# Moving the shares and gated inputs of a scan's last block from GpSimd to VectorE, and the order of the rank products on TensorE

### Which function is being tuned?

```python
# layer 2: gated scan over time
forget_gate = sigmoid(x @ W_f.T + b_f)
input_gate  = sigmoid(x @ W_i.T + b_i)
gate_sum    = forget_gate + input_gate + EPS
forget_norm = forget_gate / gate_sum
input_norm  = input_gate / gate_sum
new_info    = input_norm * (x @ W_h.T + b_h)
log_cumprod = cumsum(log(forget_norm + EPS), axis=1)
scaling     = exp(log_cumprod[:, -1:] - padded[:, :-1])   # padded: log_cumprod behind a leading zero
hidden      = cumsum(scaling * new_info, axis=1) + exp(log_cumprod) * initial_hidden[:, None]
x = x + hidden
# layer 3: linear layer with a rank 8 part of each batch element
layer = base_layer + x_a @ x_b.T          # x_a, x_b: 512 x 8 for each element
x = x + (x + x @ layer)
...
```

### What was edited?

For the last block, the product of input gate and reciprocal (`last_share`) and the product of candidate and share (`last_info`) go from GpSimd to VectorE, in all three groups. The scaling of the carry for `h` = 1 and 2 (`carry_half` on ScalarE) goes to VectorE too, into `decay_half`. `JOINED` goes from 0 to 3: `factor_products(b)` of elements 1, 2 and 3 is issued between `chunk_products(b, 2)` and `chunk_products(b, 3)`, as that of element 0 is already, and no longer behind the last products of element b - 1. The two lines on TensorE that read `JOINED` are `if b <= JOINED` and `if JOINED <= b < B - 1`. The order of `times_n(1)` and `later_share(2, 0)` on GpSimd is exchanged.

```diff
--- before.py
+++ after.py
@@ -52,7 +52,7 @@
             29: [("s", 3)], 30: [("r", 3, 1), ("r", 3, 2)], 31: [("r", 3, 4), ("r", 3, 5)]}
 
 AHEAD = 4
-JOINED = 0
+JOINED = 3
 
 
 def moved_up(table, kinds):
@@ -89,8 +89,8 @@
     return {FIRST_REST + 16 * e + first + gap * m: (m, e + 1) for e in range(2) for m in range(C)}
 
 
-REST_SUMS, REST_SCANS, REST_FOLLOWING = rest_at(0), rest_at(5), rest_at(8)
-REST_FORGET, REST_CARRY, REST_TOTAL = rest_at(3), rest_at(4), rest_at(6)
+REST_SHARES, REST_SCANS, REST_INFO = rest_at(0), rest_at(5), rest_at(8)
+REST_FORGET, REST_TOTAL = rest_at(3), rest_at(6)
 REST_PRODUCT, REST_LATER = rest_at(4), rest_at(9)
 
 UNITS = {3 + (9 * u + 4) // 5: u for u in range(4 * C)}
@@ -870,13 +870,6 @@
                 nc.scalar.activation(gst[:, m, group[h], 1:SEG], flast[m][:, side[h]].rearrange("p (b t) -> p b t", t=TS),
                                      ACT.Copy, bias=EPS2).then_inc(s_g, 1)
 
-            def carry_half(m, h):
-                n = 2 * C * last + rank(m, h)
-                act.wait_ge(s_P, n - 1)
-                act.wait_ge(l_z, 1)
-                nc.scalar.activation(pz2.rearrange("p (b t) -> p b t", t=SEG)[:, :, 0], pout[:, m, group[h], TS],
-                                     ACT.Copy, scale=ratio[:, last:NBLK]).then_inc(s_car, 1)
-
             def total_half(m, h):
                 act.wait_ge(s_S, scanned(m, h))
                 nc.scalar.activation(left[:, m, group[h], last - 1], sfx[:, m % 2, group[h], 1], ACT.Copy, scale=sup[:, C - 1:C]).then_inc(s_t, 1)
@@ -1081,8 +1074,6 @@
                 x3_high(k)
                 if k in REST_FORGET:
                     forget_half(*REST_FORGET[k])
-                if k in REST_CARRY:
-                    carry_half(*REST_CARRY[k])
                 if k in REST_TOTAL:
                     total_half(*REST_TOTAL[k])
 
@@ -1278,16 +1269,6 @@
                 pool.wait_ge(s_r, PIECES * C * (NBLK - 1) + rank(m, h))
                 nc.gpsimd.tensor_tensor(flast[m][:, side[h]], flast[m][:, side[h]], rlast[m][:, side[h]], ALU.mult).then_inc(s_fr, 1)
 
-            def last_share(m, h):
-                pool.wait_ge(s_r, PIECES * C * (NBLK - 1) + rank(m, h))
-                nc.gpsimd.tensor_tensor(ilast[m][:, side[h]], ilast[m][:, side[h]], rlast[m][:, side[h]], ALU.mult).then_inc(s_in, 1)
-
-            def last_info(m, h):
-                pool.wait_ge(s_vs, final(m, h))
-                pool.wait_ge(d_n[m], 16 * last)
-                pool.wait_ge(s_cb, m + 1)
-                nc.gpsimd.tensor_tensor(nst[:, m, side[h]], cand[:, m, side[h]], ilast[m][:, side[h]], ALU.mult).then_inc(s_n, 1)
-
             def later_share(m, h):
                 pool.wait_ge(s_in, final(m, h))
                 pool.wait_ge(s_S, scanned(m, h))
@@ -1306,30 +1287,22 @@
             add_P(last - 1, 2)
             add_P(last - 1, 3)
             forget_product(0, 0)
-            last_share(0, 0)
             forget_product(1, 0)
-            last_share(1, 0)
             later_share(0, 0)
             add_half(0, 0)
             later_share(1, 0)
             forget_product(2, 0)
-            last_share(2, 0)
             add_half(1, 0)
             times_n(0)
+            times_n(1)
             later_share(2, 0)
-            times_n(1)
-            last_info(0, 0)
             forget_product(3, 0)
-            last_share(3, 0)
             add_half(2, 0)
-            last_info(1, 0)
             x3_low(0)
             later_share(3, 0)
             times_n(2)
-            last_info(2, 0)
             x3_low(1)
             add_half(3, 0)
-            last_info(3, 0)
             times_n(3)
             times_n(C)
             x3_low(2)
@@ -1348,10 +1321,8 @@
                 x3_low(k - 3)
                 if k in REST_PRODUCT:
                     forget_product(*REST_PRODUCT[k])
-                    last_share(*REST_PRODUCT[k])
                 if k in REST_LATER:
                     later_share(*REST_LATER[k])
-                    last_info(*REST_LATER[k])
                     add_half(*REST_LATER[k])
             for k in range(SLOTS - 3, SLOTS):
                 x3_low(k)
@@ -1719,9 +1690,14 @@
                 dve.wait_ge(s_gs, final(m, h))
                 nc.vector.reciprocal(rlast[m][:, side[h]], rlast[m][:, side[h]]).then_inc(s_r, 1)
 
+            def last_share(m, h):
+                dve.wait_ge(s_r, PIECES * C * (NBLK - 1) + rank(m, h))
+                nc.vector.tensor_tensor(ilast[m][:, side[h]], ilast[m][:, side[h]], rlast[m][:, side[h]], ALU.mult).then_inc(s_in, 1)
+
             def shares_of(m, h=0):
                 last_sum(m, h)
                 last_recip(m, h)
+                last_share(m, h)
 
             def later(m, h):
                 dve.wait_ge(s_g, final(m, h))
@@ -1740,11 +1716,10 @@
                 n = 2 * C * last + rank(m, h)
                 zeros = pz2 if h else pz
                 dve.wait_ge(s_P, n - 1)
-                if h == 0:
-                    if m == 0:
-                        dve.wait_ge(s_bd, known(last))
-                    nc.vector.tensor_scalar(zeros.rearrange("p (b t) -> p b t", t=SEG)[:, :, 0], pout[:, m, group[h], TS], ratio[:, last:NBLK],
-                                            None, ALU.mult).then_inc(s_car, 1)
+                if m == 0 and h == 0:
+                    dve.wait_ge(s_bd, known(last))
+                nc.vector.tensor_scalar(zeros.rearrange("p (b t) -> p b t", t=SEG)[:, :, 0], pout[:, m, group[h], TS], ratio[:, last:NBLK],
+                                        None, ALU.mult).then_inc(s_car, 1)
                 dve.wait_ge(s_g, final(m, h))
                 dve.wait_ge(s_car, n)
                 dve.wait_ge(s_X, C * (last - 1) + m + 1)
@@ -1756,6 +1731,13 @@
                 dve.wait_ge(s_t, C * (NBLK - 2))
                 run, begin = (s[:, group[h], :].rearrange("p b q -> p (b q)")[:, ::-1] for s in (left[:, m], fresh))
                 nc.vector.tensor_tensor_scan(run, run, begin, 0.0, ALU.mult, ALU.add).then_inc(s_F, 1)
+
+            def last_info(m, h):
+                dve.wait_ge(s_vs, final(m, h))
+                dve.wait_ge(d_n[m], 16 * last)
+                to, share = nst[:, m, side[h]], ilast[m][:, side[h]]
+                dve.wait_ge(s_cb, m + 1)
+                nc.vector.tensor_tensor(to, cand[:, m, side[h]], share, ALU.mult).then_inc(s_n, 1)
 
             dve.wait_ge(s_hs, TS * NBLK + 1)
             nc.vector.memset(konst[:], 1.0).then_inc(s_one2, 1)
@@ -1783,26 +1765,31 @@
             following(1, 0)
             later(2, 0)
             shares_of(3)
+            last_info(0, 0)
             decay_half(2, 0)
             hidden(0)
             later(3, 0)
+            last_info(1, 0)
             following(2, 0)
             hidden(1)
             decay_half(3, 0)
+            last_info(2, 0)
             following(3, 0)
             hidden(2)
+            last_info(3, 0)
             hidden(3)
             for k in range(C, SLOTS):
                 hidden(k)
-                if k in REST_SUMS:
-                    shares_of(*REST_SUMS[k])
+                if k in REST_SHARES:
+                    shares_of(*REST_SHARES[k])
                 if k in REST_SCANS:
                     if k == min(REST_SCANS):
                         dve.wait_ge(l_z, 2)
                     later(*REST_SCANS[k])
                     decay_half(*REST_SCANS[k])
-                if k in REST_FOLLOWING:
-                    following(*REST_FOLLOWING[k])
+                if k in REST_INFO:
+                    following(*REST_INFO[k])
+                    last_info(*REST_INFO[k])
             for t in (1, 3):
                 dve.wait_ge(s_op, NT * (B - 1) + t + 1)
                 dve.wait_ge(d_out[t], 16 * (B - 1))
```

### Where does the old version spend its time?

The page is one execution under the profiler, slowest core; times in us unless marked ns, Lnnn a source line. Parts: engine busy times, 40 slices in busy tenths (PEclk is TensorE's granted clock), DMA queues, the critical chain, the costliest instruction groups (busy, mean ns, idle before and its releaser), DMA issues. The chain is left out here.

```text
span 1353.8 us, 51260 instructions
## 1 busy us (share of the span) xinstructions
PE 1332.4 (98%) x21246; PEld 894.8 (66%) x21246; DVE 1040.5 (77%) x2686; ACT 797.9 (59%) x2749; POOL 837.1 (62%) x731
## 2 busy tenths in 40 slices
PE   8999999999999999999999999999999999999998
PEld 6656666666666666666666666666666655777776
DVE  5756878787878787878787878787767788898662
ACT  4388465657566666666666666666665644434332
POOL 3255665656565665656565656574746668898773
PEclk9999999999999999999999999999999999999999
DMA  9771141413141414141414131312123434878773
GB/s 373 280 268 38 26 73 26 73 26 73 25 73 26 73 26 73 26 72 26 72 26 73 27 71 30 68 25 41 26 41 72 111 75 97 296 253 265 248 266 122
DMA packets 304297, 134.75 MB, mean 100 GB/s; under 512 B 273073, under 2 KB 275249, under 8 KB 300866
## 3 DMA queue, kind: packets, MB, share of 16 engines
q1 hardware_dynamic: 303600, 131.10, 37.8%
q10 hardware_dynamic: 466, 0.38, 0.1%
HBM read 80.07 MB, written 51.38 MB: 97 GB/s over the span
## 5 line engine op out<-in xcount | busy, mean ns | idle before, releaser
L534 PEld LDWEIGHTS recb<-hs,scanS 128*128 128x128 f16 x16352 | 477.3, 96 | 136.7 <-DVE hs L1645 132.9
L534 PE MATMUL recb<-hs,scanS 128*128 128x32 f16 x16352 | 488.4, 176 | 4.3 <-DVE hs L1645 3.3
L801 ACT ACTIVATE hs<-pre 128x64 f16<-128x64 f32 x512 | 131.2, 256 | 388.2 <-DVE pre L1630 382.4
L1436 DVE RECIPROCAL gates<-gates 128x64 f32<-128x64 f32 x480 | 244.9, 531 | 0.0
L1630 DVE TENSOR_REDUCE pre<-recb 128x64 f32<-128x128 f32 x511 | 149.1, 292 | 122.2 <-PE recb L534 100.0
L1645 DVE TENSOR_TENSOR hs<-konst,hs 128x64 f16<-128x64 f32 x512 | 114.3, 223 | 106.3 <-ACT konst L802 105.9
L1126 POOL TENSOR_SCALAR hbuf<-hbuf,sup 128x512 f32<-128x512 f32 (+2 forms) x61 | 94.0, 1541 | 131.9 <-ACT hbuf L806 131.9
L1134 POOL TENSOR_TENSOR gates<-gates 128x512 f32<-128x512 f32 x60 | 76.3, 1271 | 87.8 <-DVE gates L1436 87.8
L806 ACT ACTIVATE hbuf<-pre 128x64 f32<-128x64 f32 x512 | 122.6, 239 | 0.0
L1141 POOL TENSOR_TENSOR xt<-xt,pout 128x512 f32<-128x512 f32 x60 | 70.9, 1182 | 74.3 <-DVE pout L1466 74.3
L796 ACT ACTIVATE recb<-xw 128x128 f32<-128x128 f32 x447 | 116.8, 261 | 0.0
(11 more groups left out here) (281 smaller groups left out, 2883.6 us busy)
## 6 DMA issues: line engine op xcount, KB each, us to landing
xt<-in_x SPq DMA_DIRECT2D x64, 256.0 KB, 4.1
out<-scanS SPq DMA_DIRECT2D x63, 256.0 KB, 2.6
n_d<-nst SPq DMA_DIRECT2D x60, 256.0 KB, 3.1
x_d<-xt SPq DMA_DIRECT2D x60, 256.0 KB, 4.4
xt<-x_d SPq DMA_DIRECT2D x28, 512.0 KB, 6.0
stage<-in_w SPq DMA_DIRECT2D x11, 1024.0 KB, 6.6
xw<-n_d SPq DMA_DIRECT2D x14, 512.0 KB, 5.3
late<-n_d SPq DMA_DIRECT2D x14, 512.0 KB, 5.8
```

The costliest lines, as they stand in the source:

```text
L534: last = nc.tensor.matmul(sums[t % 2][:, m].rearrange("p a b -> p (a b)"), w[:, k, m * P:(m + 1) * P], hs[:, k].rearrange("p a b -> p (a b ...
L801: nc.scalar.activation(hs[:, :, 0, :], pre[t % 2][:], ACT.Tanh, scale=unscale).then_inc(s_h, 1)
L1436: nc.vector.reciprocal(piece, piece).then_inc(s_r, n)
```

### How long did it take before?

| | |
|---|---|
| median of 3 runs | 1355.57 us (1354.89 to 1358.37) |
| profiled execution | 1355.57 us, its span 1353.8 us |
| TensorE (PE) busy over the span | 98% |
| VectorE (DVE), ScalarE (ACT), GpSimd (POOL) busy | 77%, 59%, 62% |
| granted TensorE clock, mean | 0.998 |
| 1150 to 1190 us: PE, DVE, ACT, POOL busy of 40.00 | 38.73, 33.26, 17.01, 34.76 us |
| 1230 to 1250 us: the same, of 20.00 | 18.71, 14.88, 10.36, 18.92 us |

### What was predicted before the run?

TensorE was taken to bound the kernel after 1137 us, with only its stalls to win: 1355.6 - 3.9 - 0.3, near 1351.5 us. The forecast was 1351.6 us, with a range of 1349.6 to 1355.0.

### What happened to the run time?

Slower: a run takes 0.8% more time than it did.

The changed kernel took 1365.53 us (median of 7 runs, 1363.99 to 1371.99) against 1355.99 us (7 runs, 1354.89 to 1358.37): ratio 1.008, 95% interval 1.0057 to 1.0102. It is 0.8% slower, and outside the range that was given. Of all 18 executions of the changed kernel on record, eight took 1362.57 to 1365.53 us and ten 1368.29 to 1371.99, so the 9.5 us between the medians of seven is the smaller figure: the median of the 18 is 1368.5 us.

What follows compares the result with a forecast made beforehand.

Steps and rivals of the forecast that it cites:

- What bounds the tail: After 1137 us TensorE's 16 sequences of about 12.77 us each bound the kernel; only its stalls can be won.
- The cost of the products: 24 moved products on VectorE: about 0.2 and 0.36 us each, near 6 us with gaps, less than the idle time won.
- The carries: Eight carries moved to VectorE add little; its 8.1 us idle behind ScalarE and TensorE's stall near 1246 us go.
- The relief of GpSimd: GpSimd gets back near 13 us from the 24 moved products: 16 x 0.46 + 8 x 0.7.
- The wait for the low part: TensorE's one 1.5 us wait for GpSimd keeps about 1.2 us, as VectorE gets 2.8 us more ahead of it.
- The new order of the rank products: On TensorE, rank products of elements 1 to 3 come about 8 us later; stalls near 1154, 1166 and 1193 us go.
- strongest way to the other side: ScalarE and GpSimd held by later rank products, VectorE pushed by 6 us: about 5 us more stalls, 1360 us; slower: 0.09.
- The clock: TensorE's waits in the tail: the prediction named no clock term and counted stalls only by their length.
- its own ceiling: TensorE's stalls in the tail: 3.9 us for VectorE plus 1.5 us for GpSimd's low part, so 5.4 us at most.

### Why was the prediction wrong?

**The main cause.** The 24 products that moved from GpSimd to VectorE read two operands from SBUF, and there VectorE waits until GpSimd's running operation is over. They took 15.6 us of VectorE's time, 7.7 us of it their own: 14 of the 24 were held, each until 0.14 to 0.28 us after a running operation of GpSimd had ended; GpSimd was busy for 3.2 to 5.0 us of each 5 us around the places of the loss. VectorE, which is what TensorE waits for there, came late with the running sums, TensorE waited 8.2 us in the tail instead of 5.4, and at two of the waits its clock fell, so that it worked at half clock for some 3.4 and 4.3 us. The changed kernel took 1365.5 us. With only the second operand of these products taken from PSUM, the kernel took 1357.0 us against 1357.1 before, which is the whole loss; with the products back on GpSimd it took 1354.3 us.

**What bounds the tail: right.** The prediction said that TensorE's sequences of 12.77 us bound the tail and that only its waits can be won or lost. All that was lost came in at such waits and at what they led to: 4.2 us up to the end of element 0 and 5.0 us in element 4.

**The cost of the products: the step that failed.** The prediction scaled a 128 x 512 product on VectorE of 0.69 us down to 0.2 us at 128 x 128 and 0.36 us at 128 x 256, near 6 us in all. The row it scaled from reads one operand from PSUM, and its time is the same in all 60 places. The moved products read two from SBUF, and took up to 1.29 us at 128 x 128 and 1.42 us at 128 x 256. Their least times, 0.27 to 0.29 and 0.40 to 0.42 us, would have given 7.7 us; the other 7.9 us are time in which they were held by GpSimd's operation. The trace of before had the sign of it: the sum of the gates on VectorE (`scalar_tensor_tensor`, 128 x 128, two operands in SBUF) took from 0.28 to 1.34 us.

The Trainium skill states this rule, in "SBUF — State Buffer", section "Who interferes with whom": "A DVE instruction with two SBUF inputs contends with a GpSimd instruction that reads SBUF"; one with at most one SBUF input outside the two-port modes does not. The traces agree: the 128 x 128 product of input gate and reciprocal took 0.29 us each time with one operand in PSUM, and 0.29 to 1.29 us with two in SBUF. The 128 x 128 reciprocals, with one SBUF input, took 0.95 us at each place.

**The carries: mis-sized too.** They were to add little. The eight for the second and third group took 4.7 us, from 0.21 to 1.18 us each for 4 elements a partition. By the same section of the Trainium skill's page `tensor_scalar` from SBUF to SBUF can use a mode that takes both of VectorE's ports and so contends with GpSimd. The trace agrees: the mean was 0.59 us, and the seven that began beside a running operation of GpSimd ended 0.03 or 0.04 us after it. Moving them still paid: VectorE's idle time behind ScalarE, 8.1 us, fell to 0.7. With carry and new order alone the kernel took 1354.3 us, with the new order alone 1359.3 us, so in the new order the carry's move is worth 5 us; beside the old order it was not tried alone.

**The relief of GpSimd: near in size, and it did not pay.** About 13 us were to come back to GpSimd, and 11.0 us did. Even where the products were not held on VectorE (one operand in PSUM, 7.7 us), the kernel was 2.7 us slower than with the products left on GpSimd. In the changed kernel GpSimd's idle time in front of the low part, behind VectorE and ScalarE, grew from 31.2 to 38.0 us.

**The wait for the low part: the other way.** The single wait of 1.5 us for GpSimd's low part was to shrink to 1.2 us, as VectorE would be 2.8 us further ahead. It became two waits, 1.26 and 2.04 us, with 0.72 us more in front of TensorE's first product with the base layer; with the products back on GpSimd it was 1.48 us, so VectorE did not get ahead, it fell behind.

**The new order of the rank products: a gain forecast, a small loss found.** The order of elements 1, 2 and 3 was to remove the waits near 1154, 1166 and 1193 us. The waits in front of elements 1 and 2 (1.10 and 0.17 us) went. The one near 1193 us stands in front of the rank products of element 4, which this order does not move: with the order alone it grew from 1.31 to 2.45 us in two parts, and it went only when the carry moved too. And each sequence with the new order takes 13.17 us instead of 12.78: where TensorE changes to another kind of product, steps of 0.32 to 0.34 us stand in place of 0.23, and the new order has four such changes in a sequence instead of three. That is part of the 0.39 us; the rest is not accounted for. ScalarE also brought the carry later (11.5 us of VectorE's idle time instead of 8.1), as the coupling through its queue would have it. With the order alone changed the kernel took 1359.3 us against 1357.1; in its trace element 4 took 1.35 us more and element 8 1.65 us more, the latter because the clock fell behind a wait that was hardly longer than before. The prediction had this coupling as its strongest way to the other side, at 1360 us with VectorE's added work. It named both parts, but put the weight on the queues; with the order put back in the changed kernel the time was still 1367.2 us.

**The clock: a term put at nothing.** The price of a wait was taken as its length. In front of element 4 TensorE waited 4.2 us, and the element took 5.0 us longer than before, though the wait of 1.3 us that stood there before is part of the comparison: 19.28 us is 12.78 of work, 4.17 of waits and 2.3 of slow clock. At the start of the tail it is the same: 2.5 us more of waits, 4.2 us lost. There TensorE had been idle for 1.8 and 2.0 us of two stretches of 5 us in a row, and the clock was at half as the work began again; at the other place it fell about 1 us into a wait of 3.62 us that followed one of 0.55. In the run with the PSUM operand, where the waits of the tail were 3.9 us in all and the longest 1.24 us, it stayed full at both places. The length of a single wait does not tell the cases apart: with the new order alone the clock fell behind a wait of 1.32 us, and in the kernel before it stayed full behind waits of 1.31 and 1.29 us. What decides it stays open here.

**What stays open.** The products' own 7.7 us cost something as well: with the PSUM operand the kernel took 1357.0 us, with the products on GpSimd 1354.3 us, 2.7 us less; the 7.9 us of waiting and what followed from them cost the other 8.5 us. In this GpSimd's own losses are contained: it is held by VectorE too, as its product of forget gate and reciprocal at 128 x 256 took 0.97 us in the changed kernel, and 0.73 us in the kernel before and with the PSUM operand, 1 us in all over four. What share of the time that is was not separated. The profiled execution of the changed kernel shows 7.6 us of the 9.5 us between the medians. Of the seven executions behind the median the two longest, 1371.2 and 1372.0 us, had a mean clock of 0.991 and 0.993, the other five 0.994 to 0.996; no trace shows what lengthened the two. Apart from this, the prediction's range began at 1349.6 us, which is a larger gain than its own ceiling allows: 1355.6 less 5.4 is 1350.2.

### What carries over to other kernels?

Before work is moved from GpSimd to VectorE, look where its operands lie, and take its price from a row with the same places of operands, not only the same shape: here a product with two SBUF operands took on average twice its own time beside a busy GpSimd, and one with an operand in PSUM never more than its own. An engine that others wait for should not be given work just because another engine is as full: moving 11 us off GpSimd did not pay for 7.7 us more on VectorE, while taking eight small carries out of a chain through ScalarE gave 5 us. And a wait of TensorE can cost more than its length, where the clock falls with it: here 2.3 us on top of 4.2.

### What did the hardware show that was not expected?

- A `tensor_scalar` of 128 x 4 took up to 1.18 us and a 128 x 128 product up to 1.29 us on VectorE; all the long ones ended within 0.3 us after an operation of GpSimd. A profile counts this waiting as VectorE's busy time.
- It goes both ways: an operation of GpSimd with 128 x 256 elements took 0.97 us beside such products and 0.73 us without.
- The scans with two SBUF operands are stretched as well: 128 x 132 from 0.43 to 1.42 us, while the 128 x 512 scan with one operand and its result in PSUM took 1.20 to 1.23 us at 64 places.
- TensorE's granted clock went to 0.50 at waits of 2.0 and 3.6 us that followed other waits within 5 us, and was back at full about 4 us after the work had begun again. In another run it did so behind a single wait of 1.32 us, while waits of 1.31 and 1.29 us left it full.
- Rank products of 16 columns put between the products with the base layer cost 0.39 us a sequence on TensorE (13.17 against 12.78 us), without any wait shown.
